# First stage of an eight-core metaformer kernel: x is also read with its channels on the partition rows, projected as it is, and the outputs are multiplied by the inverse deviation

## The chip, the cores and the metric

The kernel runs on all 8 cores of one Trainium2 chip. Each core works on its own half of one of four videos and exchanges nothing with the others. The metric is the device time of the slowest core in microseconds, the median of several executions.

## What is computed

The input is (32, 56, 56, 96): four videos of 8 frames, 96 channels. Two layers follow each other; the change is in the first projection of the first one.

```python
# layer 0
x = x + conv0(_ln_c(x))          # _ln_c: (v - mean) / sqrt(var + eps) over the 96 channels
t = t + ffn0(_ln_t(t))           # fp8 / fp16 rounding, hidden 384
# layer 1: a 5x5 depthwise convolution with a gate, and ffn1

# conv0, the part the change touches
xt = x @ w_ft + b_ft                         # per pixel, all 8 frames
ctx_t, gates_t = xt[..., :C], xt[..., C:]    # C = 96, 3 gates
...                                          # two temporal convolutions, gelu, gates
xs = x @ w_f + b_f
q, ctx, gates = xs[..., :C], xs[..., C:2 * C], xs[..., 2 * C:]
...                                          # two spatial convolutions, gelu, gates
mod = ctx_all @ w_h + b_h
out = q * mod * mod_t
return out @ w_proj + b_proj
```

## The kernel before

A core owns 4 frames (`OWN`) and reads all 8 (`T`) of its video, in 28 strips (`R`) of two image rows, that is 112 pixels (`POS`). The stages run one after the other: **A** (this change) normalises and projects each strip; **B** does the depthwise convolutions, two channels at a time, as matmuls on `spat` (pixels x frames x 99 values) and `temp`, which lies in the tile `second`; **C** multiplies q, mod and mod_t, projects, and runs the first FFN; **G** is the 5x5 convolution of layer 1; the last stage is the second FFN. Every engine has its own program, written out by hand: `turns(count, lead, tail, turn)` calls `turn(k, ...)` for k from -lead, and an operation for strip n stands in the turn in which it is called with n. What holds engines together is semaphores only. All loads and stores go through the queue of SP, in the order of its program.

In stage A, turn k of TensorE does this. `tr_a(k, 0)` transposes the 4 own frames of strip k (4 transposes of 112 x 96, L511), `s_ctx(k-1)` makes the spatial context and gates (4 matmuls of 99 columns, L527), `tr_a(k, 1)` transposes the other 4 frames, `q(k-1)` makes q (one matmul of 448 columns, L518), and `t_ctx(k-1, 0)` and `t_ctx(k-1, 1)` make the temporal context in 7 matmuls of 99 columns (L536). A float32 matmul appears in the trace as two weight loads and two matmuls (here called pieces), a transpose as one of each.

The other engines prepare x. VectorE takes the statistics (`bn_a`, L293) and the reciprocal of the deviation (L307), GpSimd multiplies x by it (`scale_a`, L315), and ScalarE makes the deviation (L302), and copies the transposes out of PSUM to `a_xT` and, in another order, to `a_xB`, so that every operand of TensorE lies in neighbouring columns. ScalarE also copies q out (L771), VectorE the two contexts (L960, L966). The mean is taken out by the weights: `centre_weights` copies back weights that were multiplied by `p_centre`. Row 96 of `a_xT` and `a_xB` holds ones, for the bias.

Two places outside stage A come up in the prediction. At the end of stage B (L625) four matmuls of one column take `sums[:, :, t]` as weights, 96 columns that are 4 floats (16 bytes) apart, and right after them (L631) four take `g3_cols[:, t, :]`, 100 neighbouring columns. In stage B ScalarE copies two channels of `second` and of `spat` to neighbouring columns (L801, L796); its source elements are 99 floats apart.

Buffers of one strip: 8 for x (`XBUF`), 2 each for the transposes and q. `keep_warm` is a row of unneeded matmuls (L488) between stages.

## Time and profile before

| | us |
|---|---|
| median of 3 runs (lowest, highest) | 656.14 (655.43, 659.87) |
| the profiled execution, its own time | 658.12 |
| its span on the slowest core (core 3) | 656.1 |
| spans of all cores | 645.2 to 656.1 |
| stage A on core 3, up to the first `keep_warm` matmul after it | 0 to 120.90 |
| busy on core 3: PE, DVE, ACT, POOL | 597.0, 543.5, 444.8, 392.3 |

The span runs from the first to the last instruction of a core. The profiled execution is 2.0 us over the median, so a sum made against its 658.1 us is moved to the median by taking off 2.0. PE is TensorE, PEld its weight loads, DVE VectorE, ACT ScalarE, POOL GpSimd, SP the queue of loads and stores. Times of rows are microseconds from the start of the core's span, durations of single instructions are nanoseconds where the row says ns or three numbers (least, median, greatest) stand together.

### The profile page before, as it was taken

How to read it: one execution, taken by the hardware profiler on the slowest of the kernel's cores; microseconds unless marked ns; L12 is line 12 of the kernel's file. 1: busy time of each engine (PE TensorE's matmuls, PEld its weight loads, DVE VectorE, ACT ScalarE, POOL GpSimd, SP SyncE). 2: the span in 40 equal slices, each digit the busy share in tenths (PEclk: the TensorE clock that was granted, in tenths of full speed). 3: DMA queues.
4: the chain of work that ended last, by engine and by line, in shares of the span. 5: the costliest groups of instructions: out<-in, count | busy, mean ns of one | idle time of the engine just before them, and what ended most of it. 6: DMA issues, size and time to landing. Idle time of an engine off the chain costs nothing. (4 is left out here: it accounts for less than half of the span.)

```text
span 656.1 us, 14899 instructions; the slowest of 8 cores (645.2 to 656.1 us)
## 1 busy us (share of the span) xinstructions
PE 597.0 (91%) x5028; PEld 504.7 (77%) x5028; DVE 543.5 (83%) x1468; ACT 444.8 (68%) x850; POOL 392.3 (60%) x455
## 2 busy tenths in 40 slices
PE   5999999999999999999899999999869997677783
PEld 5999899888888888888788877777669996344452
DVE  4767775499999999999947999999873666999996
ACT  3666665787777777777417888888842222798895
POOL 5333432368888888888514788888886663022235
PEclk9999999999999999999959999999968999666556
DMA  8656628356745465441027522222005992012223
GB/s 217 183 160 175 167 85 238 92 137 176 182 144 157 106 177 161 125 126 45 1 64 195 150 65 75 76 64 71 27 2 129 256 246 77 1 42 54 53 54 94
DMA packets 37175, 76.29 MB, mean 116 GB/s; under 512 B 16458, under 2 KB 25098, under 8 KB 36910
## 3 DMA queue, kind: packets, MB, share of 16 engines
q1 hardware_dynamic: 37102, 75.36, 42.7%
q8 instruction: 41, 0.67, 0.4%
q14 instruction: 32, 0.26, 0.1%
HBM read 65.71 MB, written 15.23 MB: 123 GB/s over the span
## 5 line engine op out<-in xcount | busy, mean ns | idle before, releaser
L1264 POOL TENSOR_TENSOR spat<-spat,f_y 112x384 f32<-112x384 f32 x56 | 54.0, 965 | 76.6 <-DVE f_y L1112 76.6
L660 PEld LDWEIGHTS ps<-w2q,f_h 128*128 128x128 fp8e5 x672 | 43.2, 117 | 51.2 <-issue 29.2
L315 POOL TENSOR_TENSOR a_x<-a_x,st_rstd 112x768 f32<-112x768 f32 x28 | 41.1, 1469 | 64.1 <-DVE st_rstd L307 64.0
L660 PE MATMUL ps<-w2q,f_h 128*128 128x96 fp8e5 x672 | 50.1, 241 | 21.7 <-ACT f_y L886 17.9
L1212 POOL TENSOR_TENSOR p1t<-g1t,tgate 64x392 f32<-64x392 f32 x48 | 48.7, 1015 | 32.6 <-DVE acct L1039 20.3
L590 PE MATMUL ps<-g1s,b_w 112*112 112x108 f32 (+1 forms) x576 | 65.8, 264 | 0.8 <-DVE spat L1028 0.7
L590 PEld LDWEIGHTS ps<-g1s,b_w 112*112 112x112 f32 x576 | 61.6, 177 | 6.2 <-issue 6.2
L590 PE MATMUL ps<-g_x,g_w 112*112 112x108 f32 (+1 forms) x576 | 59.5, 267 | 3.1 <-POOL g_x L1294 2.7
L590 PEld LDWEIGHTS ps<-g_x,g_w 112*112 112x112 f32 x576 | 58.8, 182 | 3.8 <-issue 3.5
L872 ACT ACTIVATE f_h<-ps 128x1344 f16<-128x1344 f32 x47 | 60.6, 1289 | 1.3 <-PE ps L651 0.6
L651 PE MATMUL ps<-f_xT,w1q 96*128 96x448 fp8e5 x168 | 54.4, 443 | 3.5 <-ACT f_h L872 3.1
L536 PEld LDWEIGHTS ps<-w_all,a_xB 97*128 97x128 f32 x392 | 48.1, 191 | 11.3 <-issue 11.3
L293 DVE BATCH_NORM_STATS2 stats<-spat 112x6 f32<-112x192 f32 x168 | 51.4, 347 | 1.8 <-POOL spat L1264 0.8
L302 ACT ACTIVATE st_rstd<-stats,cols 112x4 f32<-112x4 f32 (+1 forms) x112 | 31.1, 296 | 31.5 <-DVE stats L293 31.5
L1088 DVE TENSOR_SCALAR f_h<-f_h,b1q 128x448 f16<-128x448 f16 x141 | 51.4, 418 | 1.0 <-ACT f_h L872 0.9
L1045 DVE TENSOR_TENSOR second<-acct,ps 64x196 f32<-64x196 f32 x96 | 49.4, 515 | 0.7
L919 ACT ACTIVATE ps<-ps,cols,gate_in 112x448 f32<-112x448 f32 x24 | 16.7, 698 | 47.4 <-PE ps L590 47.4
L1222 POOL TENSOR_TENSOR p2t<-g2t,tgate 64x392 f32<-64x392 f32 x48 | 48.7, 1015 | 0.0
L536 PE MATMUL ps<-w_all,a_xB 97*128 97x99 f32 x392 | 47.6, 273 | 0.0
L801 ACT ACTIVATE b_tx<-second 128x392 f32<-128x392 f32 x48 | 44.6, 929 | 0.0
L315 POOL TENSOR_TENSOR f_x<-f_xn,st_rstd 112x384 fp8e5<-112x384 f32 x28 | 31.9, 1138 | 18.6 <-DVE st_rstd L307 18.4
L1202 POOL TENSOR_TENSOR b_su<-b_su,cols 56x232 f32<-56x232 f32 x48 | 39.5, 824 | 5.5 <-ACT b_su L796 5.5
(122 smaller groups left out, 1689.5 us busy)
## 6 DMA issues: line engine op xcount, KB each, us to landing
b_w<-strip_copies SPq DMA_DIRECT2D x24, 593.2 KB, 5.8
g_w<-strip_copies SPq DMA_DIRECT2D x24, 593.2 KB, 7.4
b_w<-strip_copies SPq DMA_DIRECT2D x24, 397.2 KB, 5.6
a_x<-in_x SPq DMA_DIRECT2D x28, 336.0 KB, 4.0
q_scratch<-a_q SPq DMA_DIRECT2D x28, 168.0 KB, 2.9
c_q<-q_scratch SPq DMA_DIRECT2D x28, 168.0 KB, 2.4
c_x<-in_x SPq DMA_DIRECT2D x28, 168.0 KB, 2.3
y<-spat SPq DMA_DIRECT2D x28, 168.0 KB, 2.8
```

The lines of the kernel that those rows point to most:

```text
L293: op = nc.vector.bn_stats(stats[:, s.slot + n % s.depth, i, :], src[:, 2 * i:2 * i + 2, :].rearrange("p t c -> p c t"))
L315: nc.gpsimd.tensor_tensor(dst, src, wide(st_rstd[:, s.slot + n % s.depth, 0:count], count), ALU.mult, **cast).then_inc(s.normed, 1)
L536: mm = nc.tensor.matmul(ps[:, A_T[h], CG * (b - lo):CG * (b - lo) + CG], a_xB[:, n % 2, TP * b:TP * b + TP], wft[:, :], start=True, stop=True)
L590: mm = nc.tensor.matmul(o[:, lo:hi], w[:, POS * (1 - off):POS * (2 - off)], rhs[:, lo + off * OWN:hi + off * OWN], start=(i == 0), stop=(i ...
L651: mm = nc.tensor.matmul(ps[:, f_bank(l, n) + m, 0:HALF], w1q[l][:, 128 * m:128 * m + 128], f_xT[:, n % DEPTH, :], start=True, stop=True)
L660: mm = nc.tensor.matmul(ps[:, F_Y, C * j:C * j + C], f_h8[:, n % 2, HALF * m + POS * j:HALF * m + POS * j + 128], w2q[l][:, m, :], start=( ...
L872: nc.scalar.activation(h16_slot(l, n), ps[:, f_bank(l, n):f_bank(l, n) + HB, 0:HALF], ACT.Copy).then_inc(sF[l].h16, 1)
L1045: op = nc.vector.tensor_tensor(temp[0:OWNP, :, 2 * p + g], acct[0:OWNP, p % 2, g], ps[OWNP * g:OWNP * g + OWNP, B_TM[p % 2], 0:NT], ALU.add)
L1088: op = nc.vector.tensor_scalar(h16_slot(l, n)[:, m, :], h16_slot(l, n)[:, m, :], b1q[l][:, m:m + 1], 0.0, ALU.add, ALU.max)
L1212: nc.gpsimd.tensor_tensor(p1t[0:OWNP, p % 2], g1t[0:OWNP, p % 2], both(tgate[0:OWNP, 0]), ALU.mult).then_inc(b_p1t, 1)
L1222: nc.gpsimd.tensor_tensor(p2t[0:OWNP, p % 2], g2t[0:OWNP, p % 2], both(tgate[0:OWNP, 1]), ALU.mult).then_inc(b_p2t, 1)
L1264: nc.gpsimd.tensor_tensor(x_row(n), x_row(n), f_y[:, n % DEPTH], ALU.add).then_inc(sF[l].out, 1)
```

## The change

The host also lays x with channels first (`x_cols`: per strip 96 rows of 112 pixels x 8 frames), and a strip of that is loaded into the new tile `a_xc`, where it takes part in all matmuls as it is, without centring or scaling and without a transpose. The scale is put in later. Row 96 of `a_xc`, where the bias is multiplied, now holds the deviation of each pixel and frame, written there by a DMA that ScalarE issues (`sd_row`). The spatial output is multiplied by the inverse deviation by ScalarE as it leaves PSUM (`s_out`), the temporal one by VectorE (`t_out`), for which a hundredth column of the temporal weights makes the deviation come out of the matmul, and `rstd_t` inverts it. q stays unscaled; `mod` is multiplied instead, by way of the spatial gates, which are multiplied once more by the inverse deviation, and of a hundredth column in `spat`. GpSimd's `scale_a`, ScalarE's copies of the transposes and the rows of ones are gone. x in the old layout is still loaded, for the statistics alone.

The frames of a pixel lie side by side in `a_xc`, so a column of one frame is 8 floats (32 bytes) from the next. `q` streams 448 such columns, `s_ctx` loads 112 such columns as weights, `t_ctx` loads 128 neighbouring ones. The rows of `temp` come out in the order pixel, frame, for which the first temporal convolution has other weights (`lanes_in`), and the gates are brought into the old order by two more matmuls between stages A and B.

```diff
-    spat = place("spat", [POS, SLABS, CG], F32)
+    spat = place("spat", [POS, SLABS, CG + 1], F32)
...
-    XBUF = 8
+    XBUF, CBUF, QBUF = 5, 5, 3
     a_x = place("a_x", [POS, XBUF, T, C], F32)
-    a_xT = place("a_xT", [C + 1, 2, HALF], F32)
-    a_xB = place("a_xB", [C + 1, 2, TT * TP], F32)
-    a_q = place("a_q", [C, 2, HALF], F32)
+    a_xc = place("a_xc", [C + 1, CBUF, POS, T], F32)
+    a_q = place("a_q", [C, QBUF, HALF], F32)
...
-        A_TR, A_Q, A_S, A_T, A_W = (0, 1), 2, 3, (4, 5), (6, 7)
+        A_Q, A_S, A_T, A_W = (0, 2), (1, 3), (4, 5), (6, 7)
...
+            def load_xc(n):
+
+                if n - CBUF + 1 > 0:
+                    sp.wait_ge(a_q_mm, n - CBUF + 1)
+                    sp.wait_ge(a_s_mm, n - CBUF + 1)
+                    sp.wait_ge(a_t_mm, 2 * (n - CBUF + 1))
+                sp.dma_start(a_xc[0:C, n % CBUF], x_cols[n]).then_inc(a_xc_in[n % CBUF], 16)
...
+            def q(n):
+                pe.wait_ge(a_xc_in[n % CBUF], 32 * (n // CBUF + 1))
+                pe.wait_ge(s_centred, 2)
+                if n - 1 > 0:
+                    pe.wait_ge(a_q_out, n - 1)
+                nc.tensor.matmul(ps[0:C, A_Q[n % 2], 0:HALF], wf[:, 0:C], a_xc[:, n % CBUF, :, 0:OWN].rearrange("c p t -> c t p"), start=True, stop=True).then_inc(a_q_mm, 1)
...
-                    mm = nc.tensor.matmul(ps[0:POS, A_S, CG * j:CG * j + CG], a_xT[:, n % 2, POS * j:POS * j + POS], wf[:, C:2 * C + 3], start=True, stop=True)
+                    mm = nc.tensor.matmul(ps[0:POS, A_S[n % 2], CG * j:CG * j + CG], a_xc[:, n % CBUF, :, j], wf[:, C:C + CG], start=True, stop=True)
                 mm.then_inc(a_s_mm, 1)
...
-                    mm = nc.tensor.matmul(ps[:, A_T[h], CG * (b - lo):CG * (b - lo) + CG], a_xB[:, n % 2, TP * b:TP * b + TP], wft[:, :], start=True, stop=True)
+                    mm = nc.tensor.matmul(ps[:, A_T[h], (CG + 1) * (b - lo):(CG + 1) * (b - lo + 1)],
+                                          a_xc[:, n % CBUF, TPOS * b:TPOS * b + TPOS, :].rearrange("c j t -> c (j t)"), wft[:, :], start=True, stop=True)
...
             after_A(pe)
+            nc.tensor.matmul(ps[:, B_GATES[0], 0:2 * NT], own_rows[:], temp[:, :, C:C + 2].rearrange("p k g -> p g k"), start=True, stop=True)
+            nc.tensor.matmul(ps[:, B_GATES[1], 0:NT], own_rows[:], temp[:, :, C + 2], start=True, stop=True).then_inc(b_gates_mm, 1)
...
+            def sd_row(n):
+
+                act.wait_ge(nA.sd, n + 1)
+                if n - CBUF + 1 > 0:
+                    act.wait_ge(a_q_mm, n - CBUF + 1)
+                    act.wait_ge(a_s_mm, n - CBUF + 1)
+                    act.wait_ge(a_t_mm, 2 * (n - CBUF + 1))
+                act.dma_start(a_xc[C:C + 1, n % CBUF], st_rstd[:, n % nA.depth, :]).then_inc(a_xc_in[n % CBUF], 16)
...
+            def s_out(n):
+                act.wait_ge(a_s_mm, n + 1)
+                act.wait_ge(nA.rstd, n + 1)
+                for j in range(OWN):
+                    op = nc.scalar.activation(spat[:, OWN * n + j, 0:CG], ps[0:POS, A_S[n % 2], CG * j:CG * j + CG], ACT.Copy, scale=spat[:, OWN * n + j, CG:CG + 1])
+                op.then_inc(a_s_out, 1)
...
             def turn(k, a):
-                a(rstd_a, k + 2)
+                a(rstd_t, k - 1, 0)
                 if k == -2:
                     centre_weights()
-                a(s_out, k - 1)
-                a(bn_a, k + 3)
+                a(bn_a, k + 4)
                 a(t_out, k - 1, 0)
+                a(rstd_t, k - 1, 1)
+                a(rstd_a, k + 2)
                 a(t_out, k - 1, 1)
```

**TensorE, one turn in stage A.** Before, with `ps` the PSUM tile and `consts` holding the identity:

```order
L511 MATMUL ps<-consts,a_x 96x112 [waits a_xB_ready,a_xT_ready,a_normed]
L511 MATMUL ps<-consts,a_x 96x112 x3
L527 MATMUL ps<-w_all,a_xT 112x99 [waits a_ones_rows,a_s_out,w_centred,a_xT_ready]
L527 MATMUL ps<-w_all,a_xT 112x99 x3
L511 MATMUL ps<-consts,a_x 96x112 [waits a_xB_ready]
L511 MATMUL ps<-consts,a_x 96x112 x3
L518 MATMUL ps<-a_xT,w_all 96x448 [waits a_q_out,a_xT_ready]
L536 MATMUL ps<-w_all,a_xB 128x99 [waits a_t_out,a_xB_ready]
L536 MATMUL ps<-w_all,a_xB 128x99 x3
```

The same turn of the changed kernel (L533 is `q`, L539 `s_ctx`, L547 `t_ctx`):

```order
L533 MATMUL ps<-a_xc,w_all 96x448 [waits a_q_out,w_centred,a_xc_in3]
L539 MATMUL ps<-w_all,a_xc 112x99 [waits a_s_out]
L539 MATMUL ps<-w_all,a_xc 112x99 x3
L547 MATMUL ps<-w_all,a_xc 128x100 [waits a_t_out]
L547 MATMUL ps<-w_all,a_xc 128x100 x3
L547 MATMUL ps<-w_all,a_xc 128x100 [waits a_t_out]
L547 MATMUL ps<-w_all,a_xc 128x100 x2
```

The 8 transposes are gone, and q stands first, on the strip of its own turn, waiting for both DMAs of `a_xc` and for centred weights.

**VectorE at the start of the program.** Before:

```order
L293 BN_STATS stats<-a_x 112x6 [waits a_x_in0]
L293 BN_STATS stats<-a_x 112x6 x3
L307 RECIPROCAL st_rstd<-st_rstd 112x8 [waits a_sd]
L951 COPY w_all<-ps 96x195 [waits w_centred_mm]
L951 COPY w_all<-ps 96x99 [waits w_centred_mm]
L293 BN_STATS stats<-a_x 112x6 [waits a_x_in1]
```

And now:

```order
L300 BN_STATS stats<-a_x 112x6 [waits a_x_in0]
L300 BN_STATS stats<-a_x 112x6 x3
L300 BN_STATS stats<-a_x 112x6 [waits a_x_in1]
L300 BN_STATS stats<-a_x 112x6 x3
L962 COPY w_all<-ps 96x195 [waits w_centred_mm]
L962 COPY w_all<-ps 96x100 [waits w_centred_mm]
```

The copies of the centred weights, for which q of strip 0 waits, now stand behind the statistics of strip 1.

**SP's queue at the start.** Before:

```order
L353 DMA a_x<-in_x 112x768
L415 DMA consts<-in_constants 128x212
L416 DMA w_all<-in_weights 100x582
L353 DMA a_x<-in_x 112x768 x3
L421 DMA p_ffn<-in_f 128x771 x2
```

And now:

```order
L360 DMA a_x<-in_x 112x768
L430 DMA consts<-in_constants 128x356
L431 DMA w_all<-in_weights 100x583
L368 DMA a_xc<-in_x_cols 96x896
L360 DMA a_x<-in_x 112x768
L368 DMA a_xc<-in_x_cols 96x896
```

Each load of x now has a load of `x_cols` beside it, and strip 0's comes ahead of x of strip 1.

## Rows read from the trace of the kernel before

**Rows 1.** Spans and granted TensorE clock of two cores, out of eight

```profile
core 0: 645.2 us, clock 0.931
core 3: 656.1 us, clock 0.910
```

**Rows 2.** The page: busy us of each engine, share of the span, instructions

```profile
PE 597.0 (91%) x5028; PEld 504.7 (77%) x5028; DVE 543.5 (83%) x1468; ACT 444.8 (68%) x850; POOL 392.3 (60%) x455
```

**Rows 3.** Timeline of TensorE in stage A: start, us, engine, line, tiles, count

```profile
98.65 0.55 PE L511 MATMUL ps<-consts,a_x 112*96 112x112 f32 x4
99.03 0.94 PE L527 MATMUL ps<-w_all,a_xT 97*112 97x99 f32 x8
99.81 0.55 PE L511 MATMUL ps<-consts,a_x 112*96 112x112 f32 x4
100.19 0.92 PE L518 MATMUL ps<-a_xT,w_all 97*96 97x448 f32 x2
100.95 1.70 PE L536 MATMUL ps<-w_all,a_xB 97*128 97x99 f32 x14
102.48 0.55 PE L511 MATMUL ps<-consts,a_x 112*96 112x112 f32 x4
```

**Rows 4.** Waits from 16 to 119 us: us in total, times, longest

```profile
POOL a_x L315 <- DVE st_rstd L307: 58.1, 24, 3.3
```

**Rows 5.** Groups of instructions in stage A, by shape: busy us, mean ns

```profile
L293 DVE BATCH_NORM_STATS2 stats<-a_x 112x6 f32<-112x192 f32 x112 | 32.1, 348 | 1.6 <-DMA a_x<-in_x 1.5
...
L966 DVE COPY second<-ps 128x396 f32<-128x396 f32 x28 | 16.0, 570 | 13.7 <-PE ps L536 13.6
...
L966 DVE COPY second<-ps 128x297 f32<-128x297 f32 x28 | 13.1, 467 | 2.7
...
L307 DVE RECIPROCAL st_rstd<-st_rstd 112x8 f32<-112x8 f32 x28 | 5.4, 194 | 1.6 <-ACT st_rstd L302 1.6
```

**Rows 6.** Core 0 and core 3: weight loads by tile, timeline, clock; ScalarE's groups

```profile
L625 PEld LDWEIGHTS ps<-cols,sums x8: 251/273/274, 324.1 to 325.3; 112*96 112x96 f32 x8
...
L631 PEld LDWEIGHTS ps<-w_all,g_cols x8: 168/168/169, 326.4 to 327.1; 96*100 96x100 f32 x8
...
324.11 1.49 PEld L625 LDWEIGHTS ps<-cols,sums 112*96 112x96 f32 x8 [0.48 <-DVE sums L1011]
...
326.41 0.81 PEld L631 LDWEIGHTS ps<-w_all,g_cols 96*100 96x100 f32 x8
...
324.00:325.40 1.40, 1.28 (x8) 1.29 (x8) 1.39 (x5) 0.00 (x0) 0.00 (x0) 1.00 0.00 0
...
L801 ACT ACTIVATE b_tx<-second 128x392 f32<-128x392 f32 x48 | 44.6, 929 | 0.0
...
L796 ACT ACTIVATE b_su<-spat 112x224 f32<-112x224 f32 x48 | 29.4, 612 | 0.5 <-POOL b_su L1194 0.5
```

**Rows 7.** Windows: us; busy PE, PEld, DVE, ACT, POOL; clock, DMA share, GB/s

```profile
80.00:88.00 8.00, 8.00 (x70) 7.20 (x69) 5.80 (x18) 4.97 (x11) 2.95 (x3) 1.00 0.45 142
104.00:112.00 8.00, 8.00 (x68) 7.06 (x66) 4.72 (x12) 4.53 (x11) 2.65 (x3) 1.00 1.03 278
```

**Rows 8.** DMA queue of SP from 20 to 24 us: packets, MB, share of 16 engines

```profile
DMA packets 548, 0.86 MB, mean 216 GB/s; under 512 B 197, under 2 KB 377, under 8 KB 547
...
q1 hardware_dynamic: 547, 0.85, 68.5%
```

**Rows 9.** Timeline at the start of the program

```profile
8.58 1.15 DVE L293 BATCH_NORM_STATS2 stats<-a_x 112x6 f32<-112x192 f32 x4 [0.60 <-DMA a_x<-in_x]
...
10.94 1.70 PE L511 MATMUL ps<-consts,a_x 112*96 112x112 f32 x8
...
15.93 1.16 DVE L293 BATCH_NORM_STATS2 stats<-a_x 112x6 f32<-112x192 f32 x4 [0.94 <-DMA a_x<-in_x]
```

**Rows 10.** Timeline between stage A and stage B

```profile
120.90 3.76 PE L488 MATMUL ps<-consts 128*128 128x128 f32 x32
...
125.28 0.56 ACT L791 ACTIVATE tgate<-second 64x196 f32<-64x196 f32 x1
```

More of the change, by code:

```diff
@@ L65, with metaformer @@
 DEPTH = 4
-def metaformer(nc, x, strips, frame_taps, weights, ffn_weights_in, constants, out):
+def metaformer(nc, x, x_cols, strips, frame_taps, weights, ffn_weights_in, constants, out):
     q_dram = nc.dram_tensor("q_scratch", (R, C, HALF), F32).ap()
@@ L111, in metaformer @@
     d_mr = place("d_mr", [POS, SLABS], F32)
+    a_rt = place("a_rt", [TP, 2, TT], F32)
     phase_base = cursor[0]
@@ L274, in after_A, with q_all_stored @@
             eng.wait_ge(s_bq, 4)
+        def q_all_stored(eng):
+            for u in range(QBUF):
+                eng.wait_ge(a_q_stored[u], 16 * len(range(u, R, QBUF)))
         def after_B(eng):
+            eng.wait_ge(b_gates, 4)
             eng.wait_ge(b_outs, PAIRS)
@@ L433, in turn @@
                 a(store_q, k - 1)
+                if k > 0:
+                    a(load_xc, k - 1 + CBUF)
                 if k == 2:
@@ L457, in _ @@
             after_B(sp)
-            for u in range(2):
-                sp.wait_ge(a_q_stored[u], 16 * (R // 2))
+            q_all_stored(sp)
             def turn(k, c):
@@ L779, in turn @@
                 if k in (4, 7):
                     ffn_weights((k - 1) // 3 - 1)
-            turns(R, 2, 1, turn)
+            turns(R, 3, 0, turn)
             nc.scalar.activation(table_warm[:, 1:2], ones[:], ACT.Gelu)
@@ L991, in turn @@
                     ffn_biases()
-            turns(R, 2, 1, turn)
+            turns(R, 3, 1, turn)
             after_A(dve)
-            dve.wait_ge(s_tmix_in, 16 * T)
+            dve.wait_ge(s_tmix_in, 16 * (T + 1))
             def make_wt(p):
@@ L1215, in prod_t2 @@
                 pool.wait_ge(b_g2t, p + 1)
-                if p == 0:
-                    for u in range(2):
-                        pool.wait_ge(a_q_stored[u], 16 * (R // 2))
                 if p - 1 > 0:
@@ L1323 @@
         edges[W * r + W - 2:W * r + W, 2:4] = 0.0
+    own_rows = np.zeros((TPOS, T, 2, OWN, TPOS), np.float32)
+    for j in range(TPOS):
+        for t in range(OWN):
+            own_rows[j, t, :, t, j] = 1.0
+    own_rows = own_rows.reshape(TP, TP)
     def below(w, b, gap=0):
@@ L1347 @@
         "strips": strips,
[L1348 removed]
+        "weights": np.concatenate([below(L0_conv_w_f, L0_conv_b_f), below(L0_conv_w_ft, L0_conv_b_ft), np.eye(CG + 1, dtype=np.float32)[:, C:C + 1], below(L0_conv_w_h, L0_conv_b_h, CG - C),
                                    below(L0_conv_w_ht, L0_conv_b_ht), below(L0_conv_w_proj, L0_conv_b_proj)], axis=1),
@@ L1358 @@
         frame_taps = np.stack([around(np.asarray(k)[order]) for k in (L0_conv_k_t0, L0_conv_k_t1)])
-        one = dict(shared, x=videos[core // 2][:, :, order], frame_taps=frame_taps)
+        frames = videos[core // 2][:, :, order]
+        one = dict(shared, x=frames, x_cols=frames.transpose(0, 3, 1, 2), frame_taps=frame_taps)
         maps.append({f"in_{n}": np.ascontiguousarray(np.asarray(v)) for n, v in one.items()})
@@ L1364 @@
     out = nc.dram_tensor("y", (R, POS, OWN, C), F32, kind="ExternalOutput").ap()
-    metaformer(nc, a["x"], a["strips"], a["frame_taps"], a["weights"], (a["f0"], a["f1"]), a["constants"], out)
+    metaformer(nc, a["x"], a["x_cols"], a["strips"], a["frame_taps"], a["weights"], (a["f0"], a["f1"]), a["constants"], out)
     run = run_bass_kernel_spmd(nc, maps, core_ids=list(range(CORES)))
```

175 lines of the change are left out of this document (73 added, 102 removed).

## The prediction

> **What bounds the kernel now.** I read the spans and clocks first [rows 1]: core 3 ends last, and its profile is the one used. The page's busy shares [rows 2] name no bottleneck for a stage, so I went to the timeline of TensorE inside stage A [rows 3]. What to see there is that every group starts where the one before it leaves off: from one turn's first transpose at 98.65 to the next one's at 102.48 are 3.83 us, and the distances between starts are 0.38 (4 transposes), 0.78 (`s_ctx`), 0.38 (4 transposes), 0.76 (`q`) and 1.53 (`t_ctx`), which add up to 3.83. TensorE is the bound of stage A: 28 strips x 3.83 = 107 of the 120.90 us before the first matmul after it [rows 10]. The waits agree: GpSimd's scaling waits long and is waited for by nobody [rows 4], and the DMA engines are 45% busy in an undisturbed stretch [rows 7].
>
> **What goes.** Both groups of transposes, 0.38 + 0.38 = 0.76 us of each turn [rows 3]. GpSimd's scaling and ScalarE's copies of transposes lay beside TensorE, so their going is worth nothing by itself. If nothing else changed, a turn would take 3.83 - 0.76 = 3.07 us.
>
> **What the remaining matmuls cost in the new layout.** This decides the sign. Their counts are the same, but `q` now streams columns that are 8 floats apart and `s_ctx` loads weights that are. A piece takes as long as the longer of its weight load and its matmul: `q` has 2 pieces of 448 columns in 0.76, 0.85 ns a column; `s_ctx` has 8 pieces with loads of 112 columns in 0.78, 0.87 ns a column; `t_ctx` has 14 with loads of 128 columns in 1.53, 0.85 ns a column [rows 3]. All of these read neighbouring columns.
>
> The trace has one case of TensorE reading spaced columns: the loads of `sums`, 4 floats apart, at the end of stage B. On core 0, where both it and its neighbour ran at a granted clock of 1.00 (on core 3 the clock fell there), 8 loads of 96 spaced columns took 273 ns each, against 168 ns for 100 neighbouring ones [rows 6]. The starts say the same: (1.49 - 0.274) / 7 = 0.174 us from load to load, 1.81 ns a column, against (0.81 - 0.168) / 7 = 0.092 us, 0.92 ns a column. ScalarE, which has nothing to do with TensorE's clock, gives nearly the same figure for a spaced source: from 224 to 392 elements its copy grows from 612 to 929 ns, 1.89 ns an element [rows 6]. So float32 elements that don't lie side by side came out of SBUF at one per 1.8 to 1.9 ns on both engines, and the contiguous ones twice as fast. I take 1.81, from the row of the same engine, for the loads of `s_ctx`: 8 x 112 x 1.81 = 1.62 us instead of 0.78. Its matmuls of 99 contiguous columns hide under that.
>
> For the moving side, `q`, no row shows spaced columns. Bounds: 0.85 ns (no penalty) and 1.89 ns. I take 1.81 here too, since the engine reads the same memory and the same limit shows on ScalarE: 2 x 448 x 1.81 = 1.62 us instead of 0.76. `t_ctx` keeps neighbouring weights; its matmul grows from 99 to 100 columns and stays under the load of 128: 1.53.
>
> New turn: 1.62 + 1.62 + 1.53 = 4.77 us, which is 0.94 more than 3.83.
>
> The Trainium skill (SBUF — State Buffer, section "Door 1: The DMA port swizzle") says that SBUF has lines of 16 bytes, that each access that crosses to a new line pays, and that a step of 4 float32 is still free. The measured row speaks against the last part: the loads of `sums` have just that step and took 273 ns against 168. By the page's limit those loads would owe their length to something else (the rival below), but a step of 8 floats is beyond it in either reading.
>
> **The other engines in such a turn.** VectorE has the statistics, 4 x 348 = 1.39 us, two multiplications in place of copies (570 and 467 ns), and three reciprocals of at most 194 each: 3.01 us [rows 5]. By overlap of neighbours the real sum is a little less (before, with the spatial copy that ScalarE takes over, 5.80 of 8 us, 2.8 a turn [rows 7]). 4.77 covers it; at 3.07 it would be nearly the bound. ScalarE loses three copies and gets four short multiplications and one DMA issue, and stays under that. The added load brings a strip's transfers from 336 + 168 KB to 840 KB, 0.86 MB. At the 278 GB/s of the stretch in which the queue was full [rows 7] that is 3.1 us, hidden under 4.77. The row of deviations is 112 packets of 32 bytes. Its price lies between nothing and the mean packet of a stretch that held 128 tiny ones: 0.685 x 16 x 4 us / 547 = 80 ns [rows 8], x 112 / 16 engines = 0.56 us. With either, DMA stays below 4.77, so it costs nothing here. `load_xc` waits for the matmuls of five strips before, and x's next load stands behind it on SP's queue, but both are four to five turns ahead of their use.
>
> **The start.** Strip 0 needed scaled x at 10.94 [rows 9]. Now `q` of strip 0 waits for the centred weights, and VectorE makes these behind the statistics of strip 1. x of strip 1 arrives behind 0.34 MB of `x_cols` and 0.07 MB more constants. Between the starts at 8.58 and 15.93 [rows 9] came two strips of x, twice 0.39 MB of `p_ffn` and a third strip, 1.82 MB in 7.35 us, or 4.0 us per MB: 1.7 us later, so 10.3; plus 1.15 of statistics and 0.6 to copy the weights: TensorE starts at 12.1, not 10.94.
>
> **Between the stages.** Two matmul groups bring the gates into order, 2 pieces each of 392 and 196 columns that are 99 floats apart: 2 x 588 x 1.81 = 2.1 us behind the `keep_warm` matmuls (1.0 at 0.85 ns). ScalarE's packing, which ended at 125.28 + 0.56 = 125.84, 4.94 after the stage [rows 10], now can't start before 3.76 + 2.1 = 5.9 and takes about 0.8 from PSUM: 6.7. That is 1.7 later; bounds 0 and 2.5.
>
> **The sum.** Stage A ends at 12.1 + 28 x 4.77 = 145.7, against 120.90: +24.8. With 1.7 between the stages: +26.5. Stages B to the end do what they did; that the pitch of `spat` is 100 instead of 99 floats I price at nothing, for both are spaced. On the profiled execution 658.1 + 26.5 = 684.6, and less the 2.0 by which it exceeds the median: **683 us**. The turn may be 4.60 (the first loads of `s_ctx` hide under `q`) to 5.0 (both streams disturb each other), -5 to +6: 678 to 689.
>
> **Rivals.**
>
> *Spacing costs nothing, so it is faster.* The loads of `sums` precede matmuls of a single column. If it was those short matmuls that could not hide a load, 0.174 us says nothing about spacing. For it: no other row of TensorE. Against it: the load itself is recorded as 273 ns, not only the distance, and 1.81 ns is ScalarE's figure. Then TensorE needs 3.07, VectorE 3.01 with its waits, and DMA 3.1 to 3.65; I take 3.25. Also 1.0 MB of stage B's first bands stands in SP's queue ahead of the last strip, 3.6 us: 12.1 + 28 x 3.25 + 3.6 = 106.7, -14.2, and +1 between the stages: **643 us**. It decides from 3.8 us a turn down.
>
> *Only the loads are slowed, not the moving columns of `q`.* A turn of 0.76 + 1.62 + 1.53 = 3.91; 12.1 + 109.5 = 121.6, +0.7 and +1.7: **658.5 us**, no change. For it: the row is one of a load. Against it: ScalarE's source is a stream as well.
>
> *Streams of spaced columns disturb each other more.* `s_ctx`'s loads run while `q` streams. With a turn of 5.3 us: +14.8, **698 us**. No row for it.
>
> **How the numbers follow.** Chances: 0.77 for the forecast, 0.11 for the fast rival, 0.09 for no change, 0.03 for the last. About 1%, 6.6 us, is what a measurement can tell from no change. Slower by more than that: 0.77 + 0.03 + a little of the third = 0.81; within 1%: 0.08; faster: 0.11. The likeliest case's own range of 678 to 689 holds about 0.7, so the range goes down to the third case, 657, and up to 694, and holds a little over 0.8.
>
> **What would show it.** In the new profile the loads of L539 should be near 280 ns instead of 178, starting 0.20 apart, and `q`'s two matmuls should start 0.81 apart instead of 0.38; a turn is 4.8 us with TensorE never idle; t_ctx stays at 1.53. TensorE's first `q` should be at 12.1 and the first matmul after the stage near 146. VectorE, the DMA queues and SP should show no waits that TensorE waits for. If the turn is 3.1 to 3.4 the spacing is free and the first rival holds, and then waits of VectorE for x or of TensorE for `a_xc` should appear; if L539's loads are slow but `q` is not, the second does.

## The result: 729 us, slower by 11%, and the profile after

The changed kernel took **728.95 us** (median of 4 runs, 728.43 to 730.17) against 655.78 of the kernel before on the same chip (4 runs): a ratio of **1.111, 95% interval [1.107, 1.114]**. The forecast was 683, with 694 as the upper end of its range. Some executions of the experiments had one die (cores 0 to 3 or 4 to 7) behind the other: the ratios leave them out, the times of e8 to e10 include them, and of the profiles of e1 and e8, which are such executions, I read only single cores.

Spans and granted clocks, which answer to [rows 1]. Core 7's recorded clock is left out of every reading: its record shows 1.00 in stage A although its turns are as long as those of the cores at 0.50.

```profile
core 0: 721.8 us, clock 0.813
...
core 3: 723.9 us, clock 0.800
...
core 7: 726.6 us, clock 0.932
```

All cores are longer, and on cores 0 and 3 the mean clock has fallen from 0.931 and 0.910 to 0.813 and 0.800. The page's busy line, answering to [rows 2], shows TensorE busy for longer with fewer instructions:

```profile
PE 659.6 (91%) x4808; PEld 548.4 (75%) x4808; DVE 532.6 (73%) x1496; ACT 427.2 (59%) x877; POOL 350.4 (48%) x424
```

The timeline of TensorE in stage A, answering to [rows 3]. Core 0 is one of two cores that ran some turns at the high clock, so it shows both levels. L533 is `q`, L539 `s_ctx`, L547 `t_ctx`, L524 and L525 transposes of the feed forward's weights.

```profile
48.02 1.77 PE L533 MATMUL ps<-a_xc,w_all 97*96 97x448 f32 x2
49.61 1.71 PE L539 MATMUL ps<-w_all,a_xc 97*112 97x99 f32 x8
51.15 1.73 PE L547 MATMUL ps<-w_all,a_xc 97*128 97x100 f32 x14
52.72 1.77 PE L533 MATMUL ps<-a_xc,w_all 97*96 97x448 f32 x2
54.31 1.71 PE L539 MATMUL ps<-w_all,a_xc 97*112 97x99 f32 x8
55.85 3.12 PE L547 MATMUL ps<-w_all,a_xc 97*128 97x100 f32 x14
...
59.89 1.80 PE L533 MATMUL ps<-a_xc,w_all 97*96 97x448 f32 x2
61.51 1.78 PE L539 MATMUL ps<-w_all,a_xc 97*112 97x99 f32 x8
63.09 3.20 PE L547 MATMUL ps<-w_all,a_xc 97*128 97x100 f32 x14
66.08 1.80 PE L533 MATMUL ps<-a_xc,w_all 97*96 97x448 f32 x2
```

Take the distances between starts. The turn from 48.02 to 52.72 is 1.59 + 1.54 + 1.57 = 4.70 us, very near the forecast's 4.77. The turn from 59.89 to 66.08 is 1.62 + 1.58 + 2.99 = 6.19. `q` and `s_ctx` are the same in both; `t_ctx`, which reads neighbouring columns, has doubled. What lies between them stands in the windows (us; busy PE, PEld, DVE, ACT, POOL; clock, DMA share, GB/s), first of core 0, then of core 3 for the stretches of [rows 7]:

```profile
48.00:52.70 4.70, 4.70 (x26) 3.56 (x26) 2.29 (x10) 2.33 (x9) 0.00 (x0) 1.00 0.70 187
60.00:100.00 40.00, 40.00 (x155) 32.64 (x154) 14.67 (x64) 11.87 (x39) 0.00 (x0) 0.50 0.54 152
...
80.00:88.00 8.00, 8.00 (x33) 6.71 (x32) 4.75 (x24) 1.78 (x6) 0.00 (x0) 0.50 0.40 115
104.00:112.00 8.00, 8.00 (x34) 6.95 (x34) 3.09 (x13) 2.31 (x9) 0.00 (x0) 0.50 0.54 163
```

The granted clock is 0.50 of 2.4 GHz, so 1.2 GHz, where before it was 1.00. The busy time doesn't tell: it is 40.00 of 40.00 us, as if nothing were wrong. On core 0 the level dropped inside the `t_ctx` group at 55.85, and no idle time is recorded before that. Waits confirm that TensorE is the bound: between 16 and 186 us on core 3 VectorE and ScalarE waited for it, and it for nobody behind the first turns. GpSimd, which waited 58.1 us in [rows 4], does nothing there. VectorE's multiplications have the length of the copies in [rows 5] (552 and 467 ns).

```profile
DVE a_rt L975 <- PE ps L547: 102.7, 29, 5.0
ACT a_q L779 <- PE ps L533: 86.2, 26, 4.5
```

The loads of `s_ctx` by line on core 3 (least, median, greatest ns), beside `sums` with 251/273/274 in [rows 6]; these were recorded at a clock of 0.50, those at 1.00:

```profile
L539 PEld LDWEIGHTS ps<-w_all,a_xc x48: 284/305/307, 63.5 to 96.5; 97*112 97x112 f32 x48
```

The start on core 3, answering to [rows 9]. Column 2 is the length, the brackets the idle time and what ended it:

```profile
5.96 1.14 DVE L300 BATCH_NORM_STATS2 stats<-a_x 112x6 f32<-112x192 f32 x4
9.88 1.16 DVE L300 BATCH_NORM_STATS2 stats<-a_x 112x6 f32<-112x192 f32 x4 [2.78 <-DMA a_x<-in_x]
...
7.47 0.60 ACTq L773 DMA_DIRECT2D a_xc<-st_rstd  x1
...
16.53 1.91 PE L533 MATMUL ps<-a_xc,w_all 97*96 97x448 f32 x2 [5.33 <-DMA a_xc<-st_rstd]
```

And between the stages, answering to [rows 10]:

```profile
192.65 5.30 PE L513 MATMUL ps<-consts 128*128 128x128 f32 x32
197.79 1.59 PE L562 MATMUL ps<-second,consts 128*128 128x392 f32 x2
199.20 0.90 PE L563 MATMUL ps<-second,consts 128*128 128x196 f32 x2
199.92 0.38 PE L585 MATMUL ps<-b_su,b_w 112*112 112x112 f32 x2
...
200.53 0.33 ACT L804 ACTIVATE tgate<-ps 128x196 f32<-128x196 f32 x1
```

The first `keep_warm` matmul after stage A stands at 192.65 where it stood at 120.90: **stage A is 71.7 us longer**, and the whole loss is 73; between the stages and in the later ones a few us go each way (below).

### The profile page after: what moved, and what is told of

Read it like the earlier page. It is cut to its first block and busy times, and to the rows that moved or that the text cites. A ratio compares the mean times of both kernels' runs of the same rounds, so it can differ in the third digit from the quotient of the medians.

```text
span 726.6 us, 14442 instructions; the slowest of 8 cores (717.2 to 726.6 us)
## 1 busy us (share of the span) xinstructions
PE 659.6 (91%) x4808; PEld 548.4 (75%) x4808; DVE 532.6 (73%) x1496; ACT 427.2 (59%) x877; POOL 350.4 (48%) x424
## 5 line engine op out<-in xcount | busy, mean ns | idle before, releaser
L1266 POOL TENSOR_TENSOR spat<-spat,f_y 112x384 f32<-112x384 f32 x56 | 57.3, 1025 | 76.4 <-DVE f_y L1127 76.4
L547 PE MATMUL ps<-w_all,a_xc 97*128 97x100 f32 x392 | 89.7, 422 | 2.4 <-DVE second L980 2.4
L975 DVE RECIPROCAL a_rt<-ps 128x4 f32<-128x4 f32 (+1 forms) x56 | 9.9, 177 | 107.9 <-PE ps L547 107.9
L547 PEld LDWEIGHTS ps<-w_all,a_xc 97*128 97x128 f32 x392 | 86.4, 332 | 2.6 <-DVE second L980 2.6
L539 PEld LDWEIGHTS ps<-w_all,a_xc 97*112 97x112 f32 x224 | 51.0, 301 | 29.4 <-issue 29.4
L673 PE MATMUL ps<-w2q,f_h 128*128 128x96 fp8e5 x672 | 48.3, 236 | 23.7 <-ACT f_y L899 19.9
L779 ACT ACTIVATE a_q<-ps 96x448 f32<-96x448 f32 x28 | 15.1, 539 | 90.3 <-PE ps L533 90.3
L1103 DVE TENSOR_SCALAR f_h<-f_h,b1q 128x448 f16<-128x448 f16 x141 | 53.2, 431 | 0.8 <-ACT f_h L885 0.7
L533 PE MATMUL ps<-a_xc,w_all 97*96 97x448 f32 x56 | 50.5, 991 | 3.1 <-DMA a_xc<-st_rstd 3.1
L539 PE MATMUL ps<-w_all,a_xc 97*112 97x99 f32 x224 | 49.9, 404 | 0.0
```

Of the source, the lines that this page charges most:

```text
L533: nc.tensor.matmul(ps[0:C, A_Q[n % 2], 0:HALF], wf[:, 0:C], a_xc[:, n % CBUF, :, 0:OWN].rearrange("c p t -> c t p"), start=True, stop=True ...
L539: mm = nc.tensor.matmul(ps[0:POS, A_S[n % 2], CG * j:CG * j + CG], a_xc[:, n % CBUF, :, j], wf[:, C:C + CG], start=True, stop=True)
L547: mm = nc.tensor.matmul(ps[:, A_T[h], (CG + 1) * (b - lo):(CG + 1) * (b - lo + 1)], a_xc[:, n % CBUF, TPOS * b:TPOS * b + TPOS, :].rearran ...
L673: mm = nc.tensor.matmul(ps[:, F_Y, C * j:C * j + C], f_h8[:, n % 2, HALF * m + POS * j:HALF * m + POS * j + 128], w2q[l][:, m, :], start=( ...
L1103: op = nc.vector.tensor_scalar(h16_slot(l, n)[:, m, :], h16_slot(l, n)[:, m, :], b1q[l][:, m:m + 1], 0.0, ALU.add, ALU.max)
L1266: nc.gpsimd.tensor_tensor(x_row(n), x_row(n), f_y[:, n % DEPTH], ALU.add).then_inc(sF[l].out, 1)
```

## The experiments

The questions: what brought the clock down, and what would have kept it up? Four theories, by the letters that the expectations use. **A**: the columns that are 8 floats apart. **B**: the idle time of TensorE before the first `q`. **C**: the missing transposes; the turn that is left doesn't bring the clock back once it is down. **D**: the supply, which now carries each strip twice and stops TensorE for some us at a time.

The measure below is the turn: the distance between the starts of successive `q` groups. From the first on, for one core of each kernel, in us (the fourth and the seventh turn hold the feed forward's transposes too):

```
before          core 3  3.8 3.8 4.4 3.8 3.8 4.4 3.8 3.8 3.8 3.8 3.8 3.8 3.8 3.8 3.8 3.8 3.8 ...
after           core 3  6.3 6.7 6.2 7.3 6.2 6.2 7.3 6.2, and so to the end
e1              core 0  6.1 8.9 5.9 7.1 6.0 6.0 7.1 3.9 3.1 3.1 3.1 3.7 3.7 3.1 7.1 5.9 6.0 6.0 5.9 6.0 ...
e2              core 1  6.2 7.0 6.1 7.2 4.2 3.9 4.5 3.9 3.9 4.0 3.9, and so to the end
e3              core 4  6.2 7.6 6.1 7.2 4.6 3.9 4.5 3.9 3.9 3.9 3.9, and so to the end
e4              core 4  4.7 6.4 6.2 7.3 4.7 4.7 5.3 4.7 4.7 4.7 4.7 4.7 4.7 5.9 6.2 6.2 6.2 6.2 6.2 6.2 ...
e5              core 0  5.5 5.5 5.5 6.1 4.7 5.5 6.1 4.7 7.3 7.7 5.5 7.3 7.7 5.5 7.3 7.7 5.5 7.3 7.7 5.5 ...
e6              core 1  3.9 9.9 7.4 8.6 3.8 3.9 4.5 3.1 3.9 3.9 3.9 3.9 3.9 3.9 4.5 3.9 3.9 3.9 3.9 3.9 ...
e7              core 0  3.1 8.5 6.0 7.1 4.4 3.1 3.7 3.1 3.5 3.6 3.1 3.1 3.8 3.1 4.9 3.1 6.7 6.0 6.0 6.0 ...
e9              core 3  3.5 5.2 3.5 4.1 3.1 6.8 7.8 3.1 3.5 3.5 3.5 3.5 3.5 3.5 7.3 6.7 6.7 6.7 6.7 6.7 ...
e11             core 0  7.4 7.4 8.5 4.3 3.8 4.4 3.8 3.8 3.8 3.8 3.8 3.8 3.8 3.8 3.8 3.8 3.8 3.8 3.8 3.8 ...
e12             core 3  3.9 10.2 7.5 5.8 3.1 3.9 4.5 3.1 3.1 3.1 3.5 3.1 3.5 3.1 10.0 4.3 3.9 3.9 3.9 3.9 ...
```

**e1: neighbouring columns.** Of the two matmul calls, the arguments that change:

```
-   wf[:, 0:C], a_xc[:, n % CBUF, :, 0:OWN].rearrange("c p t -> c t p")
+   wf[:, 0:C], a_xc[:, n % CBUF].rearrange("c p t -> c (p t)")[:, 0:HALF]
-   a_xc[:, n % CBUF, :, j], wf[:, C:C + CG]
+   a_xc[:, n % CBUF].rearrange("c p t -> c (p t)")[:, POS * j:POS * j + POS], wf[:, C:C + CG]
```

> The changed kernel with the operands of q and of the spatial projection taken from neighbouring columns of the same tile (the first 448 columns for q, 112 for each of the 4 projections). Which pixels and frames they multiply is then not the reference's; sizes, counts and order are. Theory A (the spaced columns keep the array waiting, and that is why the clock stays at the lower level of 1.2 GHz): the clock goes to 1.00 early in the first stage and stays, a turn takes 3.1 to 3.4 us, the first stage ends near 110, whole about 645. Theory B (the clock fell in the idle time before the first q and nothing in the stage brings it back): the clock stays at 0.50, q takes 1.50, the spatial projection 1.50 and the temporal 3.0 us at 1.67 ns a column, a turn 6.0, whole about 722.

708.59 us, ratio 1.077 [1.067, 1.088]. That is neither the 645 nor the 722 of the two expectations. The same stretch on two cores of one die, core 2 and then core 3:

```profile
60.00:100.00 40.00, 40.00 (x169) 33.92 (x169) 17.09 (x73) 11.46 (x39) 0.00 (x0) 0.52 0.68 179
...
60.00:100.00 40.00, 36.56 (x265) 30.88 (x265) 25.57 (x105) 20.38 (x68) 0.00 (x0) 1.00 0.89 252
```

Same program, same stretch: core 2 is busy all the time, from 61.5 us on at half clock with turns of 6.0; core 3 has idle time, the high clock and turns mostly of 3.1. So spacing is not the whole cause (A falls as the only one): without it two cores (4 and 6) stayed at the low clock throughout, and four (0, 1, 2 and 5) fell back around the 15th turn or before.

**e2 and e3: one of the two operands spaced.** e2 takes only the second pair of lines of e1's edit, so that `q` stays spaced; e3 only the first, so that the loads of `s_ctx` stay spaced.

> The changed kernel with neighbouring columns for the spatial projection's weights alone (which pixels they hold is then not the reference's); q still streams columns 8 floats apart. Theory A: if the streamed columns alone hold the clock down, it stays at 0.50 and a turn is 1.62 + 1.50 + 3.0 = 6.1, whole about 725; if not, the clock is 1.00 and a turn is 1.60 + 0.78 + 1.55 = 3.9, whole about 662. Theory B: 0.50, about 725.

> The changed kernel with neighbouring columns for q alone (the first 448 of the tile, so q is not the reference's); the spatial projection still loads weights whose columns lie 8 floats apart. Theory A: either 0.50 and a turn of 1.50 + 1.57 + 3.0 = 6.1, whole about 724, or 1.00 and 0.76 + 1.55 + 1.55 = 3.9, whole about 662. Theory B: 0.50, about 724.

722.0 and 728.4 us (one execution each); the expectations had 662 or about 725. At the high clock a turn took 3.9 in both, against 3.1 with neither and 4.7 with both: each spaced operand costs 0.8 us, and the two prices add up. Three cores of e2 (1, 3, 7) and two of e3 (2, 4) came to the high clock behind the feed forward's transposes and kept it to the end of the stage; the others fell or never rose. The slowest core, which sets the time, was one of those.

**e4: no idle time before the first `q`.**

```
-   WARM_A, WARM_B, WARM_C, WARM_G = 8, 16, 4, 20
+   WARM_A, WARM_B, WARM_C, WARM_G = 40, 16, 4, 20
```

> The changed kernel with 40 instead of 8 unneeded matmuls at the start, so that TensorE has no idle time ahead of the first q. Theory B (the idle time at the start loses the clock): the clock is 1.00 through the first stage, a turn is 4.7 us, the stage ends near 149 and the whole is about 686. Theory A (spaced columns lose it): the clock falls some microseconds after the first turns and then stays at 0.50 as before, whole 720 to 729.

729.13 us, ratio 1.110 [1.103, 1.117]: nothing gained. The first turn was now 4.7 on five cores, but all had lost the level by the fourth; core 4 later had nine turns at it, and lost it so:

```profile
85.79 1.77 PE L533 MATMUL ps<-a_xc,w_all 97*96 97x448 f32 x2
87.39 1.71 PE L539 MATMUL ps<-w_all,a_xc 97*112 97x99 f32 x8
88.93 2.99 PE L547 MATMUL ps<-w_all,a_xc 97*128 97x100 f32 x14
```

No idle time is recorded in these nine turns. B falls: the start is not where the clock is lost for good.

**e5: e4 with eight idle transposes to a turn,** of the size and number of those that the change removed (written to a bank that nobody reads; skipped where `ffn_weights` uses the bank).

```
     a(t_ctx, k, 1)
...
+    for _ in range(8 if k not in (4, 7) else 0):
+        nc.tensor.transpose(ps[0:C, A_W[1], 0:POS], ident[0:POS, 0:C], ident[0:POS, 0:POS])
```

> The changed kernel, spaced columns as they are, with TensorE kept busy up to the first q (40 warm matmuls) and 8 transposes of the identity added at the end of each turn but two; their result is used by nobody, and they are of the size of those that the change removed. Theory C (the clock goes down and stays down because the turn without transposes holds too little dense work; it rose in the first profiles only right after the turns with the weights' transposes): the clock stays at 1.00, a turn takes 4.7 + 0.76 = 5.5 us, the whole is 685 to 700, faster than without the added work. Theory D (gaps in the supply or the spaced columns themselves bring it down): the clock falls all the same, a turn takes 6.2 + 1.5 = 7.7 us, whole 755 to 770.

737.58 us, ratio 1.122 [1.117, 1.128], between the two expectations. The cores' mean clock rose from 0.81 to 0.86 to 0.90, but a turn holds 0.77 us more. TensorE of core 0 (L559 are the idle transposes):

```profile
101.43 1.77 PE L533 MATMUL ps<-a_xc,w_all 97*96 97x448 f32 x2
103.02 1.71 PE L539 MATMUL ps<-w_all,a_xc 97*112 97x99 f32 x8
104.57 2.87 PE L547 MATMUL ps<-w_all,a_xc 97*128 97x100 f32 x14
107.23 1.70 PE L559 MATMUL ps<-consts 112*96 112x112 f32 x8
...
116.41 1.80 PE L533 MATMUL ps<-a_xc,w_all 97*96 97x448 f32 x2
118.03 1.71 PE L539 MATMUL ps<-w_all,a_xc 97*112 97x99 f32 x8
119.58 1.73 PE L547 MATMUL ps<-w_all,a_xc 97*128 97x100 f32 x14
```

No idle time stands in these rows, and yet the level goes down inside `t_ctx`, right behind the two spaced groups, and is back by 119.58; then it goes down again, 20.5 us after the first time. So the clock goes down with both operands spaced, supply or no supply (A in part), and with the transposes it comes back (C).

This can be counted. From the first `q` to the end of stage A, the cores of the changed kernel, e4 and e5 show 50 drops of the granted clock, and 46 of them have no idle time of TensorE on record within 7 us before them. All the other experiments, with one operand spaced or none, show 83, and each of these has a wait of TensorE within that time or across the drop, the shortest of 0.47 us (e3, core 7). Cores whose record can't be used, like core 7 above, are left out. The drops without idle time don't come after a fixed time: core 3 of e5 held the level for eleven turns of 5.5 before one such drop. What about the spaced groups does it no run shows.

**e6: the eight idle transposes with neighbouring columns** (e1's edit and e5's).

> As the run with spaced columns and 8 idle transposes, but q and the spatial projection read neighbouring columns (of other pixels and frames than the reference's). TensorE's work is then that of the kernel before. Theory C: clock 1.00, a turn of 3.8 us as before, whole 655 to 665. Theory D with gaps as the cause: a fall after the gaps of the first turns, cores that differ, whole 680 to 720.

**676.1 us**, ratio 1.027 [1.021, 1.034], above the 655 to 665 of theory C. Core 6, and a window of core 1:

```profile
86.53 3.06 PE L547 MATMUL ps<-w_all,a_xc 97*128 97x100 f32 x14 [1.47 <-DVE second L984]
...
92.36 1.56 PE L539 MATMUL ps<-w_all,a_xc 97*112 97x99 f32 x8
93.76 1.73 PE L547 MATMUL ps<-w_all,a_xc 97*128 97x100 f32 x14
...
60.00:130.00 70.00, 69.64 (x578) 61.99 (x577) 41.49 (x168) 32.47 (x109) 0.00 (x0) 1.00 0.93 247
```

Behind a wait of 1.47 us the clock was down (VectorE's statistics, waiting for x, stood ahead of its multiplication), and within the next turn it was back, long after the last of the feed forward's transposes: the idle ones were enough. On core 1 the loss in the second turn, in a wait of 3.58, was made good only behind the fourth; from 60 to 130 its clock read 1.00, with turns of 3.9. No core of e6 stayed down.

**e7: e6 without the idle transposes.**

> Neighbouring columns for q and the spatial projection (other pixels and frames than the reference's), 40 warm matmuls at the start and no idle transposes. Theory B (idle time ahead of the first q): 1.00 throughout, turns of 3.1 to 3.4 us, whole about 645. Theory C: the clock falls in the stage, cores differ, whole 690 to 715. Theory D: the same as C here; the run with 8 idle transposes tells them apart.

701.74 us (one execution), within theory C's 690 to 715. Core 0:

```profile
79.12 1.15 DVE L300 BATCH_NORM_STATS2 stats<-a_x 112x6 f32<-112x192 f32 x4 [1.88 <-DMA a_x<-in_x]
...
80.80 1.80 PE L547 MATMUL ps<-w_all,a_xc 97*128 97x100 f32 x14 [1.58 <-DVE second L980]
...
89.61 2.84 PE L547 MATMUL ps<-w_all,a_xc 97*128 97x100 f32 x14 [2.39 <-DVE second L980]
92.25 1.70 PE L533 MATMUL ps<-a_xc,w_all 97*96 97x448 f32 x2
...
96.00:116.00 20.00, 20.00 (x84) 17.30 (x84) 7.84 (x32) 6.01 (x22) 0.00 (x0) 0.50 0.52 147
```

VectorE's statistics wait for x, and TensorE behind them for VectorE. Turns of 3.1 to 3.9 hold the high clock, and so does the one with a wait of 1.58; behind the wait of 2.39 it is low and never returns. The length of a wait alone doesn't decide: core 1 lost the level beside one of 1.19. Seven of eight cores went that way. Between e6 and e7 nothing differs but the idle transposes: 25.6 us less with *more* work. Whether other added matmuls would do the same was not tried. In all kernels without idle transposes (after, e1 to e4, e7) every return to the high clock inside stage A lies behind a turn with the feed forward's transposes, none elsewhere.

**e8 to e10: a version that is right and might win.** GpSimd, idle in stage A, lays the own frames side by side, so that `q` and `s_ctx` read neighbouring columns of the true data; `WARM_A` 40; the feed forward's weights behind the first five strips; the weights centred one turn of VectorE earlier. Of the edit, the copy:

```
...
+   a_xo = place("a_xo", [C + 1, 2, HALF], F32)
+   nc.gpsimd.tensor_copy(a_xo[:, n % 2].rearrange("c (t p) -> c t p", t=OWN),
+                         a_xc[:, n % CBUF, :, 0:OWN].rearrange("c p t -> c t p")).then_inc(a_packed, 1)
```

e8 has four idle transposes to a turn. e9 also issues x of the first five strips ahead of all `x_cols` but the first, and e10 is e9 with eight idle transposes.

> A version that computes the reference: GpSimd, idle in this stage, copies the own frames of a_xc to a tile in which they lie side by side, and q and the spatial projection read that; 40 warm matmuls, the FFN weights loaded behind the first five strips, the weights centred ahead of the second strip's statistics, and 4 idle transposes a turn. Theory C: if 4 transposes are enough for the clock, a turn is 3.07 + 0.38 = 3.45 us, the stage ends near 113 and the whole is about 648; if the clock falls, turns are 6.4 and the whole is about 730. Theory D: with fewer gaps at the start the clock stays, 648 too, unless DMA makes gaps later.

> The kernel of e8 (GpSimd lays the own frames side by side, four idle identity transposes of 112 columns to a turn, 40 warming pieces) with one edit: SyncE issues the first five strips of x ahead of all strips laid channels on rows but the first, and the weights of the feed forward behind them. In e8 VectorE's statistics of the fourth strip waited 5.15 us for x (core 2, at 27.9) and the multiplication of the first turn's outputs stood behind them, so that TensorE stood still for 4.08 us and then ran at half clock. If such a standstill is what brings the clock down while too little other work brings it back up (theory C), the turns behind the second are 3.5 us from the start and the cores of e8 that lost 25 to 50 us lose only what the standstills around the fifteenth turn (loads of the bands) cost: some cores still fall there with four transposes. Expected: slowest core 660 to 700, fastest 645 to 652. If the order of the loads does not matter (the bytes are the same, 336 KB twice to a strip), as e8: 705 to 725.

> As e9, with eight idle identity transposes of 112 columns to a turn in place of four. A turn at the high clock is then 1.56 (two projections of 448 columns and eight of 112, side by side) + 1.53 (frame pairs) + 0.77 = 3.86 us, against 3.1 + 0.4 with four. Theory C: as in e6, with the neighbouring columns and eight transposes, each core is back at the high clock within one to three turns of any standstill; the slowest core is then close to the median one. Stage A: first projection at 16 to 17, 27 turns of 3.9 and 6 us of standstills and first feed forward turns, so it ends at about 130 where before it ended at 120.9: 655.8 + 9 = 660 to 668, a little better than e6 (676.1) by the second turn's standstill. A version that beats the kernel before would need the first projection at 12 as well. Rival: the clock is lost for good in single cores all the same; then 700.

720.93 (706.76 to 727.54), 732.51 (705.11 to 743.54) and 677.78 us (667.47 to 682.17). Packing works: turns of 3.5 and 3.9 at the high clock, and little waiting for GpSimd after the first strips. Single cores of e8 (core 0: 652.8) beat the slowest core of before, the slowest never. With four transposes some cores came back after one to six turns of 6.7, and others not at all; with eight all came back within four. The reordered loads didn't do away with the standstill: the second turn still lasted 4.2 to 8.4 us in e10. The strip that VectorE waits for there is the sixth, by its place in VectorE's order, in e8 too and not the fourth as the expectation had it; and the sixth is issued behind the feed forward's weights in both. So e9's 660 to 700 missed with every execution; of e10's four one, the fastest, lies in the expected 660 to 668. Of e8's two forecasts, 648 and 730, neither came.

**e11: the kernel before with the changed kernel's loads alone.** Five buffers of x instead of eight, and each strip also loaded channels on rows, which nobody reads.

```
-   XBUF = 8
+   XBUF = 5
+   a_xd = place("a_xd", [C, 4, POS, T], F32)
+   def load_xd(n):
+       if n >= 4:
+           sp.wait_ge(a_xd_in[n % 4], 16 * (n // 4))
+       sp.dma_start(a_xd[:, n % 4], x_cols[n]).then_inc(a_xd_in[n % 4], 16)
...
```

> The kernel before, with its transposes, scaling and copies untouched, but with the changed kernel's loads: five buffers of x instead of eight, and each strip also loaded channels on rows (336 KB more a strip, in the changed kernel's order) into buffers that nothing reads. It puts the price of the second reading of x by itself. If the supply alone sets the late start and the long second turn: first multiplication some 2 to 3 us later than before's 13.3, a standstill of 2 to 4 us in the first turns and another near the fifteenth, turns of 3.8 otherwise, 658 to 666. Theory C (the transposes are what brings the clock back after a standstill) says that it stays at that: the standstills are there, the clock returns behind each. Rival D (standstills of the supply bring the clock down for good, transposes or not): several cores run 5 to 6 us a turn behind the fifteenth turn and the time is 690 or more.

667.46 us, ratio 1.017 [1.012, 1.023]. Core 0:

```profile
14.00:24.00 10.00, 8.41 (x38) 7.57 (x39) 4.35 (x15) 3.94 (x11) 2.97 (x3) 0.57 1.05 245
24.00:40.00 16.00, 16.00 (x72) 14.26 (x72) 5.56 (x16) 4.57 (x11) 4.23 (x3) 0.50 0.51 140
60.00:100.00 40.00, 40.00 (x339) 35.98 (x338) 29.74 (x92) 24.03 (x53) 14.93 (x11) 1.00 0.90 259
```

The late supply takes the clock away here too (turns of 7.4), and at the latest behind the first feed forward transposes it is back on every core and stays at 1.00 with turns of 3.8 to the end of the stage, at a DMA share of 0.90. D falls as the cause of the loss for good: the same loads without the other edits cost 11 us, not 73. The second standstill, near the fifteenth turn, doesn't occur in e11; that the clock returns behind it too is shown by e6, e10 and e12.

**e12: e10 with its idle transposes only in the turns 0 to 6 (but 4) and 14 to 20,** where the supply had held TensorE up; these turns are counted from 0, as in the code.

```
-   for _ in range(8 if k not in (4, 7) else 0):
+   for _ in range(8 if (k <= 6 or 14 <= k <= 20) and k not in (4, 7) else 0):
```

> The kernel of e10 with its eight idle transposes in the turns 0 to 3, 5, 6 and 14 to 20 only, where the loads held TensorE up in all runs so far, and none in the others. If the clock needs them only to come back after a standstill (theory C, in its narrow form), the turns without them take 3.1 to 3.5 us and stay so, stage A ends at about 120 to 125, and the time is 650 to 662. If a turn of 3.1 us without them does not hold the clock by itself (theory C in its wide form: without the transposes it sinks sooner or later), most cores fall somewhere in the turns 7 to 13 or behind the 21st, each fallen turn costs 2.9 us, and the slowest core is at 680 to 700.

674.76 us (672.3 to 678.66), ratio 1.029 [1.019, 1.039]. Core 3, then core 0:

```profile
85.30 3.31 PE L547 MATMUL ps<-w_all,a_xc 97*128 97x100 f32 x14 [3.69 <-DVE second L984]
88.40 1.70 PE L559 MATMUL ps<-consts 112*96 112x112 f32 x8
89.89 1.35 PE L533 MATMUL ps<-a_xo,w_all 97*96 97x448 f32 x2
91.07 0.94 PE L539 MATMUL ps<-w_all,a_xo 97*112 97x99 f32 x8
...
63.91 2.13 PE L547 MATMUL ps<-w_all,a_xc 97*128 97x100 f32 x14 [1.52 <-DVE second L984]
```

The narrow form of C is nearest to what the turns show: where nothing stops TensorE, 3.1 us a turn without transposes held the clock. It held on seven of eight cores in turns 7 to 13, and on seven of eight from turn 21 on; core 5 lost it at 125.3 us, in the last turn but one, beside a wait of 1.27 for GpSimd's copy. Core 3 lost it in a standstill and had it back behind the first eight transposes. Core 0 lost it in a wait of 1.52 where it had no transposes, and got it back after three turns of the next stretch that has them. The time missed the expected 650 to 662: at the loads of stage B's bands a turn took up to 10.0 us (on core 3 VectorE waited 4.0 us for x and TensorE 3.69 for VectorE).

## Why the prediction was wrong, by its steps

**The prices of spaced columns: right.** 4.70 measured against 4.77 at the clock they were taken at, `q` 1.59 (forecast 1.62), `s_ctx` 1.54 (1.62). With neither operand spaced a turn was 3.1, with either one 3.9, with both 4.7; forecast 3.07, 3.91 for one, 4.77. The rival in which spacing costs nothing is refuted, and so are the one in which only the loads are slowed (e2) and the one in which the streams disturb each other (5.3 a turn). Both streams were as slow at the low clock: 1.62 and 1.58.

**"`t_ctx` keeps neighbouring weights ... : 1.53": the step that failed.** It was taken from a row at the full clock, and that the clock would stay there was never put down as a condition of the sum. At the low clock the group takes 2.99: 28 x (2.99 - 1.53) = +41 us. The row of [rows 7] shows a clock of 1.00, but it shows it for a turn with eight transposes and neighbouring columns, and the change touched both. Shown by e4 to e7, e11 and e12: (1) the level is lost in a standstill of TensorE, and with both operands spaced also without one; (2) with the transposes it comes back, without them it came back nowhere. The changed kernel has the first twice over and lacks the second. The steps of the price, each against its own kernel before: the loads 11 us (e11), then the transposes taken out and not made up for, to +43 (e7, one execution), then the spaced operands, to +73 (e4, after). This is one order of the steps; taken in another, their shares would differ.

The Trainium skill (TensorE: Matmul & The Clock Gate, section "Why this matters for your kernels") advises to keep TensorE busy without gaps to hold the high level. The standstills of e7 and e12 agree with it; core 0 of the changed kernel at 55.85 doesn't, since no gap is recorded there. The same page of the Trainium skill (section "Part 4: PE-mode transpose") says that a transpose in TensorE's transpose mode doesn't count as activity for the clock the way a matmul does. The idle transposes of e6, recorded as MATMUL of 112x112, are what separates 676 from 702 us, and where they stand the clock comes back. If they are of the kind that this page of the Trainium skill speaks of, the measurement decides against it; which kind they are no run here shows.

**"TensorE starts at 12.1": missed by 4.4 us.** VectorE's second statistics stood at 9.88 as the forecast had it (10.3), and the centred weights were copied by 11.46. But `q` waited until 16.53 for the row of deviations, which had been issued at 7.47. That row was priced at nothing, for the stage as a whole. At the start it took 9 us from issue to landing behind the large loads in flight, and only 3.5 in the stretch from 60 to 100. The Trainium skill (DMA: Bandwidth & Descriptors, section "Queues, rings and completion order") says that a transfer's semaphore increment lands only after the earlier writes of the same DMA engines, across queues, so that a queue of its own doesn't let a small transfer past. The 9 us agree.

**Between the stages: +1.7 forecast, +3.7 measured.** The first matmuls of stage B on core 3 before:

```profile
124.50 0.36 PE L573 MATMUL ps<-b_su,b_w 112*112 112x112 f32 x2
```

From the first `keep_warm` matmul that is 3.60 us, and after 199.92 - 192.65 = 7.27. The gates took 199.92 - 197.79 = 2.13, the forecast's 2.1. The rest is `keep_warm` at the low clock, 5.14 for 3.60: the same failed step once more.

**The sum.** Stage A ended at 192.65 instead of 145.7: +41 from `t_ctx`, +4.4 from the start, and 1.6 left for the feed forward's turns and the second one, less `q` and `s_ctx` being 0.04 under their forecast a turn. With 2.0 more than forecast between the stages that makes 49 us; the span of the slowest core exceeds the forecast's 682.6 by 44.0. The 5 between lie in the later stages: from the first matmul of stage B to its end core 3 took 723.9 - 199.92 = 524.0 us against 656.1 - 124.50 = 531.6, and core 7, the slowest, ended 2.7 behind core 3. The base may have had a part in this: before, core 3's granted clock from 327 to 344 was 0.51 where core 0's was 1.00, and core 0 took 645.2 - 123.83 = 521.4 us for the same stages. How much of the 7.6 comes from that no run here takes apart.

**The other engines, DMA and SP: no cost here, but one step was wrong.** The DMA share was 0.40 to 0.54 and TensorE waited for none of them behind the second turn. But x's next load doesn't stand "four to five turns ahead" of its use: on core 3 the 17th strip's x was issued at 82.41 us, behind `load_xc`, and read at 92.73, under two turns later. At 6.2 us a turn that was enough. In e7, at the high clock, it leaves 5.0 to 6.4 us, and where other transfers of SP's queue come between it is too little: the statistics at 79.12 waited 1.88 us for x issued at 73.15, and in e12 (core 3) those at 83.62 waited 4.00 us for x issued at 75.86. TensorE's standstills near the fifteenth turn follow from these. The forecast's view of the changed profile asked for a turn of 4.8 with TensorE never idle; the second half was there, and said nothing about the clock.

## What to carry to other kernels

A row's duration on TensorE holds for the clock of its stretch. Before pricing the removal of cheap matmuls from a loop that is bound by TensorE, put down the granted clock as a term: which rows of that loop bring it back after a standstill, and are they the ones that go? Read the clock beside the busy share, since 100% busy at half clock looks like a perfect stage; and where a change adds loads ahead of the first matmul, ask what a small transfer on another queue has to wait for.
